# Raw attention scores through a DRAM scratch, head mixes as 60-row blocks on quarter tiles

**Profile.** How to read it: one execution, slowest core, us unless ns; L and a number is a source line. 1 busy time by engine, 2 the same in 40 slices (tenths; PEclk the granted TensorE clock), 3 DMA queues, 4 the chain that set the end, 5 groups by cost and what they waited for, 6 DMA issues and landing times. The chain is left out here.

```text
span 2559.4 us, 61856 instructions
## 1 busy us (share of the span) xinstructions
PE 2488.2 (97%) x20864; PEld 2355.1 (92%) x20864; DVE 1787.0 (70%) x5534; ACT 1123.2 (44%) x3855; POOL 794.0 (31%) x1760
## 2 busy tenths in 40 slices
PE   8699999999999999999999997899999999999998
PEld 8599999999999999999999997799999999999997
DVE  4577777777777777777777775767676767676763
ACT  3255555555555555555555555333333333333331
POOL 2355445454555455544555453000000000000000
PEclk9799999999999999999999998999999999999998
DMA  5012000000000000000000000101010101011100
GB/s 166 13 40 61 16 18 17 15 16 18 17 14 16 18 18 14 18 16 18 15 16 16 18 17 25 25 21 33 21 32 21 32 21 33 22 31 26 27 21 18
DMA packets 83075, 65.22 MB, mean 25 GB/s; under 512 B 7882, under 2 KB 82586, under 8 KB 82978
## 3 DMA queue, kind: packets, MB, share of 16 engines
q1 hardware_dynamic: 81922, 63.06, 8.9%
q0 software_dynamic: 1056, 1.07, 0.2%
HBM read 46.06 MB, written 18.04 MB: 25 GB/s over the span
## 5 line engine op out<-in xcount | busy, mean ns | idle before, releaser
L489 ACT ACTIVATE at_ex<-at_bank,at_shift 120x165 f32<-120x165 f32 x1088 | 417.6, 392 | 223.2 <-POOL at_shift L423 221.4
L658 PE MATMUL at_bank<-co_kron,at_ex 121*83 121x120 f32 (+1 forms) x4352 | 509.2, 266 | 0.0
L646 PE MATMUL at_bank<-at_kt,at_qg 128*120 128x166 f32 x2176 | 493.6, 308 | 5.0 <-DVE at_qg_r L615 4.9
L647 PE MATMUL at_bank<-at_kt_r,at_qg_r 128*120 128x166 f32 x2176 | 484.8, 304 | 0.0
L658 PEld LDWEIGHTS at_bank<-co_kron,at_ex 121*83 121x83 f32 (+1 forms) x4352 | 476.3, 152 | 0.3 <-issue 0.3
L429 POOL TENSOR_TENSOR at_ex<-at_ex,at_scale 120x495 f32<-120x495 f32 (+1 forms) x384 | 370.8, 966 | 168.7 <-DVE at_scale L564 168.6
L891 ACT ACTIVATE ex_act_g<-ex_bank 128x480 f32<-128x480 f32 x264 | 150.8, 571 | 608.4 <-PE ex_bank L96 608.4
L646 PEld LDWEIGHTS at_bank<-at_kt,at_qg 128*120 128x120 f32 x2176 | 339.4, 183 | 22.3 <-issue 16.6
L1014 DVE TENSOR_TENSOR ex_hid<-ex_act_g,ex_bank 128x480 f32<-128x480 f32 x264 | 171.2, 649 | 262.4 <-ACT ex_act_g L891 262.2
L647 PEld LDWEIGHTS at_bank<-at_kt_r,at_qg_r 128*120 128x120 f32 x2176 | 353.0, 183 | 0.0
L557 DVE TENSOR_REDUCE at_neg_max<-at_bank 120x3 f32<-120x495 f32 (+1 forms) x384 | 240.7, 627 | 139.7 <-PE at_bank L647 139.4
(11 more groups left out here) (199 smaller groups left out, 5305.0 us busy)
## 6 DMA issues: line engine op xcount, KB each, us to landing
ex_h<-h_scratch SPq DMA_DIRECT2D x22, 360.0 KB, 3.8
ex_hres<-h_scratch SPq DMA_DIRECT2D x22, 360.0 KB, 3.8
out<-ex_y SPq DMA_DIRECT2D x88, 90.0 KB, 1.7
em_x<-in_xT SPq DMA_DIRECT2D x32, 216.0 KB, 2.6
at_tok<-in_txt SPq DMA_DIRECT2D x64, 96.0 KB
at_res<-in_txt SPq DMA_DIRECT2D x64, 96.0 KB
h_scratch<-at_hout SPq DMA_DIRECT2D x64, 96.0 KB
at_tok<-h_scratch SPq DMA_DIRECT2D x64, 27.8 KB
```

Of the source, the lines that this page charges most:

```text
L489: last = act.activation(ex[0:HQ, j % EX, k, :], ps_s[b][0:HQ, k * SE:k * SE + S], ACT.Exp, bias=shift[:, b, k:k + 1], accum_out=total[:, b ...
L646: pe.matmul(out, qg[:, pa, t * HQ:(t + 1) * HQ], kt[:, pa, :], start=True, stop=False)
L647: last = pe.matmul(out, qg_r[:, pa, t * HQ:(t + 1) * HQ], kt_r[:, pa, :], start=False, stop=True)
L658: last = pe.matmul(bank_[b][0:keys.stop - keys.start, n * HQ:(n + 1) * HQ], ex[0:HQ + 1, j % EX, n, keys], kron[:], start=True, stop=True)
```

**Timings so far.**

| | before |
|---|---|
| time, median of 3 runs | 2565.6 us (2564.91 to 2565.8) |
| the profiled execution: its time, its span | 2561.21 us, 2559.4 us |
| busy over the span: TensorE, VectorE, ScalarE, GpSimd | 97%, 70%, 44%, 31% |
| granted TensorE clock, mean | 0.986 of full speed |
| DMA: packets, moved, mean rate | 83075, 65.22 MB, 25 GB/s |
| time of the packets of the hardware queue, share of 16 engines' span | 8.9% (81922 packets, 63.06 MB) |
| issue to landing of a 90 KB store of rows to DRAM (median of 88) | 1.7 us |
| 600 to 1200 us: images begun (GpSimd's reciprocal root, once an image) | 26 |
| 600 to 1200 us: VectorE's 311 and 310 multiplications that make `qg` | 116.9 and 115.5 us |
| 600 to 1200 us: a VectorE copy of 82x360 from PSUM, a ScalarE one of 83x360 | 526 ns, 471 ns |

**Task.**

```python
q, k, v = (qkv[0] * scale, qkv[1], qkv[2])
attn = jnp.einsum('bhqd,bhkd->bhqk', q, k)
attn = jnp.einsum('bhqk,hg->bgqk', attn, Wl) + bl[None, :, None, None]
attn = jax.nn.softmax(attn, axis=-1)
attn = jnp.einsum('bhqk,hg->bgqk', attn, Ww) + bw[None, :, None, None]
out = jnp.einsum('bhqk,bhkd->bqhd', attn, v).reshape(B, S, D)
h = h + out @ Wproj + bproj
```

**Modification.** Queries and keys are no longer multiplied by Wl on VectorE. TensorE forms the raw scores of each head (contraction 32: a pair of heads, with the other head's rows of the query set to zero) for 55 queries at a time, ScalarE and VectorE copy them to SBUF, SyncE's queue stores them to a DRAM scratch, and ScalarE's queue reads them back with 5 queries by 12 heads on 60 partitions, twice, at partitions 0 and 64. The first mix is then a matmul with a 60x60 block matrix per half tile, the second one with 61x60; the four land on different 64x64 quarters of the array, and their instructions are interleaved. Keys lie in three blocks of 55, values are written straight into their zero-padded tiles (three slots at either half), and the value products have 55 rows, 32 columns and 85 moving columns. The loop's body holds four images in place of two, tokens are loaded one image earlier, and the output projection one image earlier too. A cut of the diff:

```diff
+HS = QS // 2
+HU = H * HS
+KB = S // 3
+KP = 64
+QB = S // 3
+TH = TILES * HS
+HEADS = (0, 1, 8, 2, 3, 10, 4, 5, 9, 6, 7, 11)
...
+        ps_o = ctx.enter_context(nc.psum_tensor("at_pair", [128, 2, 512], F32))
+        bank = [ctx.enter_context(nc.psum_tensor(f"at_bank{n}", [128, 512], F32)) for n in range(5)]
+        ps_s, ps_m, ps_q = bank[0:2], bank[2:4], bank[4]
...
+        am = sb("am", [128, 2, 3 * H, TH])
...
+            def put_scores(n, p, b):
+                wait(sp, s_lg[b], 32 * (n - 1))
+                sp.sem_inc(s_go_dma, 1)
+                sp.wait_ge(s_sc0, 3 * n + b + 1)
+                sp.wait_ge(s_sc1, 3 * n + b + 1)
+                for r in range(4):
+                    sp.dma_start(scores_dram[p, QB * b:QB * (b + 1), 3 * r:3 * r + 3, :].rearrange("q h k -> q (h k)"),
+                                 sc[64 * (r % 2):64 * (r % 2) + QB, b, r // 2, :]).then_inc(s_put[b], 16)
...
+            def get_scores(n, p, b):
+                act.wait_ge(s_put[b], 64 * (n + 1))
+                act.sem_inc(s_go_act, 1)
+                wait(act, s_s, GROUPS * (n - 1) + (1, 2, 4)[b])
+                units = scores_dram[p].rearrange("(u s) h k -> u (s h) k", s=HS)
+                first, end = QB // HS * b, QB // HS * (b + 1)
+                for r in range(2):
+                    lo = first + (first + r) % 2
+                    hi = end - (end - 1 + r) % 2
+                    act.dma_start(lg[64 * r:64 * r + HU, p, lo // 2:(hi - 1) // 2 + 1, :],
+                                 units[lo:hi:2].rearrange("u x k -> x u k")).then_inc(s_lg[b], 16)
...
+                if j in (1, 2, 3) and has(i + 1):
+                    get_scores(i + 1, (u + 1) % 2, j - 1)
+                if j < 3 and has(i + 1):
+                    act.wait_ge(s_sc, 3 * (i + 1) + j + 1)
+                    wait(act, s_put[j], 64 * (i + 1))
+                    act.activation(sc[0:KP + QB, j, 0, :], ps_o[0:KP + QB, 0, 0:3 * S], ACT.Copy).then_inc(s_sc0, 1)
...
+                if j == 3 and has(i + 2):
+                    act.wait_ge(s_qk, i + 3)
+                    wait(act, s_sc, 3 * (i + 2))
+                    kr = blocks(ps_q[DR:, 6 * (KB + 1):9 * (KB + 1)], KB + 1, KB)
+                    act.activation(blocks(k_main[:], KB, KB), blocks(ps_q[:, 3 * (KB + 1):6 * (KB + 1)], KB + 1, KB),
+                                   ACT.Identity, bias=bk[:]).then_inc(s_k, 1)
+                    for half in range(2):
+                        act.activation(blocks(k_rest[half * DR:(half + 1) * DR, :], KB, KB), kr, ACT.Identity,
+                                       bias=bkr[DR:, :]).then_inc(s_k, 1)
...
+            def queries(n):
+                dve.wait_ge(s_k, 3 * (n + 1))
+                main, rest = ps_q[:, 0:3 * (KB + 1)], ps_q[0:DR, 6 * (KB + 1):9 * (KB + 1)]
+                for odd, dst in enumerate((q_even, q_odd)):
+                    dve.tensor_scalar(blocks(dst[:], KB, KB), blocks(main, KB + 1, KB), bq[:], even[:, odd:odd + 1],
+                                      ALU.add, ALU.mult).then_inc(s_q, 1)
+                for odd in range(2):
+                    dve.tensor_scalar(blocks(q_rest[odd * DR:(odd + 1) * DR, :], KB, KB), blocks(rest, KB + 1, KB), bqr[:],
+                                      even[0:DR, odd:odd + 1], ALU.add, ALU.mult).then_inc(s_q, 1)
+            def keys_values(n, u):
+                dve.wait_ge(s_vmm, n + 1)
+                wait(dve, s_av, n - 3)
+                lower, upper, every = slice(0, KP), slice(KP, 2 * KP), slice(0, 2 * KP)
+                for rows, slot_, src, cols in ((every, 0, every, slice(0, D)), (lower, 1, upper, slice(0, D)),
+                                               (upper, 1, lower, slice(0, D)), (lower, 2, lower, slice(D, 2 * D)),
+                                               (upper, 2, lower, slice(D, 2 * D))):
+                    dve.tensor_tensor(win(u, rows, slot_), per_head(ps_q[src, cols]), per_head(bv[src, :]), ALU.add
+                                      ).then_inc(s_v, 1)
...
+                if j < 3 and has(i + 1):
+                    dve.wait_ge(s_sc, 3 * (i + 1) + j + 1)
+                    wait(dve, s_put[j], 64 * (i + 1))
+                    dve.tensor_copy(sc[0:KP + QB, j, 1, :], ps_o[0:KP + QB, 1, 0:3 * S]).then_inc(s_sc1, 1)
...
+            def scores(n, b):
+                if b == 0:
+                    pe.wait_ge(s_k, 3 * (n + 1))
+                    pe.wait_ge(s_q, 4 * (n + 1))
+                    wait(pe, s_h1, 2 * (n - 2))
+                else:
+                    pe.wait_ge(s_sc0, 3 * n + b)
+                    pe.wait_ge(s_sc1, 3 * n + b)
+                for m, (q, k) in enumerate(((q_even, k_main), (q_odd, k_main), (q_rest, k_rest))):
+                    for r in range(4):
+                        rows = slice(32 * r, 32 * r + 32)
+                        last = pe.matmul(ps_o[64 * (r % 2):64 * (r % 2) + QB, r // 2, m * S:(m + 1) * S],
+                                         q[rows, QB * b:QB * (b + 1)], k[rows, :], start=True, stop=True)
+                last.then_inc(s_sc, 1)
+            def logits_and_mix(n, p, j, im, jm):
+                nl, nm = 0, 0
+                if has(n):
+                    nl = len(group_tiles(j))
+                    if j in (0, 1, 3):
+                        pe.wait_ge(s_lg[(j + 1) // 2], 32 * (n + 1))
+                    wait(pe, s_exp, GROUPS * n + j - 1)
+                if has(im):
+                    nm = len(group_tiles(jm))
+                    pe.wait_ge(s_norm, GROUPS * im + jm + 1)
+                    wait(pe, s_m0, GROUPS * im + jm)
+                    wait(pe, s_m1, GROUPS * im + jm)
+                pe.sem_inc(s_go, 1)
+                for k in range(max(nl, nm)):
+                    if k < nl:
+                        for r in range(2):
+                            last = pe.matmul(ps_s[j % 2][64 * r:64 * r + 64, k * S:(k + 1) * S], kron_l[64 * r:64 * r + HU, :],
+                                             lg[64 * r:64 * r + HU, p, j * GROUP + k, :], start=True, stop=True)
+                        if k == nl - 1:
+                            last.then_inc(s_s, 1)
+                    if k < nm:
+                        for blk in range(3):
+                            for r in range(2):
+                                to, width = KP * (1 - r), GROUP * HS
+                                out = ps_m[blk // 2][to:to + KB, blk % 2 * H * width:(blk % 2 + 1) * H * width].rearrange(
+                                    "p (g c) -> p g c", c=width)[:, :, k * HS:(k + 1) * HS]
+                                last = pe.matmul(out, ex[64 * r:64 * r + HU + 1, jm % EX, k, KB * blk:KB * (blk + 1)],
+                                                 kron_w[64 * r:64 * r + HU + 1, :], start=True, stop=True)
+                        if k == nm - 1:
+                            last.then_inc(s_m, 1)
+            def values(p, u):
+                for pairs, at in ((range(0, 4), 0), (range(4, 6), TH)):
                     for odd in range(2):
+                        for blk in range(3):
+                            for pair in pairs:
+                                g = 2 * pair + odd
                                 w = slice(g * VW + VW - DH * (odd + 1), g * VW + VW - DH * (odd + 1) + VW)
+                                to = 32 * (pair - pairs[0])
+                                for r in range(2):
+                                    half = 1 - r
+                                    rows = slice(KP * half, KP * half + KB)
+                                    slot_ = 2 if blk == 2 else (blk + half) % 2
+                                    last = pe.matmul(ps_o[to:to + VW, r, at:at + TH], vz[rows, u, slot_, w],
+                                                     am[rows, p, blk * H + g, :], start=(odd + blk == 0),
+                                                     stop=(odd == 1 and blk == 2))
...
+                n, js, ps = (i, j + 1, u % 2) if j < GROUPS - 1 else (i + 1, 0, 1 - u % 2)
+                im, _, jm = ago(i, u, j, 2)
+                if has(n) or has(im):
+                    logits_and_mix(n, ps, js, im, jm)
+                if j == 0 and has(i + 2):
                     pe.wait_ge(s_xhat, 2 * (i + 3))
+                    wait(pe, s_v, 5 * (i + 2))
                     for t in (1, 0):
                         pe.transpose(ps_q[0:DM, t * NT:(t + 1) * NT], xhat[:, t, 0:DM], ident[:])
                         last = pe.transpose(ps_q[0:DR, SE + t * NT:SE + (t + 1) * NT], xhat[:, t, DM:D], ident[:])
                     last.then_inc(s_t, 1)
+                if j < 2 and has(i + 1):
+                    scores(i + 1, j + 1)
+                if j == 2 and has(i + 2):
+                    pe.wait_ge(s_xlo, 2 * (i + 3))
+                    width = 3 * (KB + 1)
+                    tokens = [blocks(t[:], KP, KB + 1) for t in x]
+                    for m in range(3):
```

(170 more changed lines are left out.)

181 lines of the change are left out of this document (65 added, 116 removed).

**Forecast.** TensorE's bound was to move to ScalarE: about 13 us busy, 1 us on three slots and 2 us of waits give 18.3 us an image, 4.8 less; 64 x 4.8 = 307 us, minus about 10, gives 2270 us, range 2130 to 2450.

**After the run.** Run time went up by 22.8%.

The changed kernel takes 3147.94 us (median of 4 runs, 3146.3 to 3156.21) against 2565.26 us for the kernel before: the ratio is 1.2282, 95% interval 1.2257 to 1.2307. It is 583 us slower, where 2270 us was forecast.

What follows compares the result with a forecast made beforehand.

Steps and rivals of the forecast that it cites:

- TensorE needs 14 to 15 us an image: In the attention, TensorE's time falls from 23.1 us an image to 14 to 15, both mixes taking 6.5 us.
- The bound moves to ScalarE: In the attention, ScalarE goes to about 13 us an image, with three score copies in and two value copies out.
- 1 us on each of three slots: In the attention, ScalarE issues reads and waits for stores right behind its copies, 1 us on each of three slots.
- 2 us for the maxima and shifts: In the attention, ScalarE waits 2 us an image on maxima and shifts, as its idle before the exponentials partly shows.
- The strongest way to slower: In the attention, quarters or weight loads don't overlap: mixes 13 us, 24.1 us an image, 2630 us; slower overall had 0.19.

**Why the prediction was wrong.**

The forecast was 2270 us; 3148 us were measured. The main cause: ScalarE runs its program in order, and the change put into it, one slot behind each copy of raw scores, a wait until the four stores of that copy have landed in DRAM. From copy to landing it is 4 to 5 us, and under 2 us of other work stands between. ScalarE stood still three times an image, 3.5, 3.3 and 4.2 us in the image looked at and 9.7 us an image on average from 600 to 1200 us, issuing of the reads included, and its next score copy, the exponentials and the mix copies stood behind that. With the reads moved back by two slots and nothing else changed the kernel took 2633.0 us: 515 of the 583 us lost were this wait and what followed from it, the clock's fall from 1.00 to 0.80 in part.

- *TensorE needs 14 to 15 us an image, since matmuls on different quarters of the array overlap.* Right in its mechanism: a tile's logits and mix took 0.37 us at full clock, against a forecast of 0.38 and 1.01 before. The sum was not reached: TensorE was busy 22.1 us an image at a clock of 0.80, and still 17.9 us at 0.94 with both repairs below.
- *The bound moves to ScalarE, about 13 us busy.* Right as a busy time, 13.1 us, but busy time was not what counted.
- *1 us on each of three slots for the reads and for stores that take over 1.7 us to land.* This term failed. It was 3 us of the sum (about 13 busy + 3 + 2 gives the forecast's 18.3 us an image) and measured 9.7 us on average, 11 in the image looked at, with 2.5 us of read issues in it. The forecast saw the wait and took the landing of one 90 KB store as its measure. Here four stores of 106 KB are issued one behind another, 1.5 us, and the landing follows 2.6 us later (the mean wait of SyncE when the reads were moved to its queue). The Trainium skill, "DMA: Bandwidth & Descriptors", section "Anatomy of one DMA — SWDGE (gpsimd) path", gives a fixed cost of about 2.0 us for a DMA on GpSimd's path, most of it the receipt of the write. These stores go through a hardware queue; the 2.6 us after the last issue are near that figure, the 4 us and more from the copy on are not, since they hold four issues in a row.
- *2 us for the maxima and shifts.* Too low: ScalarE waited 69.0 / 18.5 = 3.7 us an image for the shifts. Before the change it was 91 us in 26 images, 3.5 us, in the very row that the forecast named. The waits for the mixes, 3.5 us, and for TensorE ahead of the score copies, 2.4 us, had no term at all. With 13.1 busy and 9.7 on the stores these make up the 32.4 us. The forecast added waits of ScalarE one by one and left out the loop of handovers: TensorE may not begin a slot until VectorE has copied the last mix out of its one bank, and VectorE works in order behind ScalarE. A second bank for VectorE's copy, with nothing else changed, took 138 us off the changed kernel, and 100 us off the one with the reads two slots later.
- *The strongest way to slower: quarters or weight loads in series, 0.76 us a tile, 2630 us.* The wrong rival: a tile took 0.37 us. No way to slower was built on the stores.
- The clock fell from 1.00 to 0.80, which the forecast had not named. With 8 products a slot that nobody reads it rose to 0.93, the gaps stayed at 8.7 us an image and the kernel took 3197.5 us, while moving the reads took the gaps away and brought the clock to 0.90. So the clock follows the gaps; how much of the 583 us went through it was not separated, since the products delay TensorE themselves.

With both repairs, the reads two slots later and the second bank, the kernel took 2533.2 us, 1.1% faster than before the change. Even then an image costs 22.5 us against the 18.3 us forecast. TensorE is busy for 17.9 us of it, in part at the lower clock. Of the 4.6 us in which it is idle some 2.3 us are waits for ScalarE, VectorE and GpSimd, and 2.1 us are gaps with no releaser named, more than half of that in the middle of the value products. The cause of these was not tried and stays open.

**What to carry to other kernels.**

When work leaves the bounding engine, price the round trip that takes its place, not only the busy time: count from the copy that feeds the stores through every issue to the landing, and compare it with the work that stands between in the program of the engine that must wait. On an engine that runs in order a wait for a DMA belongs as many slots behind its cause as the trip needs, and a buffer that one engine fills and another empties is worth a second copy where a bank is free: here it took off 100 us even after the longer wait was gone. An idle time named after one engine (here VectorE's copy, 7.7 us an image) can mostly be another's standstill: move the suspected wait alone and see.

**What was not expected of the hardware.**

- One issue took SyncE 1.5 / 4 = 0.37 us and ScalarE 0.83 / 2 = 0.41 us, so six reads an image cost ScalarE's program 2.5 us.
- The instruction queue q8 carried 316 packets, 5.18 MB, against 36 packets, 0.59 MB before; the loop body of four images in place of two may be the reason, which was not tried. The value products also had gaps in their middle with nothing named as releaser: 7.2 us in 600 to 1200 us of the changed kernel, 26.6 us with the reads two slots later, 32.8 us (1.2 us an image, up to 3.6 us at a time) with the second bank as well. Whether they belong to the instruction loads was not tried either. Neither explains the 583 us, since moving the reads gave 515 of them back with the same body.
- 3.6 times as much traffic (237 against 65 MB, the DMA engines busy for 37% of the attention in place of 6%) did no visible harm: with the reads two slots later the same traffic ran at 128 GB/s, against 96 GB/s in the changed kernel.
